# Weights loaded and folded in the stage that checks the edges' order

## The diff under test

ScalarE's queue now issues the weight loads, from the start of the order stage, in two lots. The transposes and the folding of the weights, and four of the eight relation products, move to the order stage, ahead of the product that gives the flag. The padded edge rows stay in SBUF, and the layout stage casts them as they are; they are read again only after a sort. The zero stores and the store of the relation weights stay in the layout stage, but are awaited at the end of SyncE's list in sums; their buffers live on in a holder `first`, closed behind sums with a barrier of its own. GpSimd sets two of the zeroed buffers that VectorE set.

```diff
+        first = ExitStack()
+        f_sb, _, f_sem, _ = tools(nc, first, "first")
+        rows_i = f_sb("rows_i", [HALF, 4, 2, P], I32)
+        rsel = f_sb("rsel", [P, 4])
+        wraw = f_sb("wraw", [P, 7, P])
+        w2raw = f_sb("w2raw", [OUT, 2, HID])
+        ws_sb = f_sb("ws_sb", [IN, OUT])
+        coeff_sb = f_sb("coeff_sb", [N_REL, N_BASES])
+        coeffT = f_sb("coeffT", [N_BASES, N_REL])
+        basis_sb = f_sb("basis_sb", [N_BASES, IN * OUT])
+        rw_sb = f_sb("rw_sb", [N_REL, IN * OUT])
+        zeros = f_sb("zeros", [P, 2048])
+        s_zeroed, s_rw_out = f_sem("s_zeroed"), f_sem("s_rw_out")
+        BASIS = 4
...
+                    eng.wait_ge(s_back, 16 * 3 * (E_TILES // 28))
+                    for n, table in enumerate((src_table, dst_table, typ_table, dst_next)):
+                        for h in range(2):
+                            eng.dma_start(rows_i[:, n, h, :], table[h * HALF:(h + 1) * HALF]).then_inc(s_again, 16)
+                    eng.wait_ge(s_again, 16 * 8)
+
+            @block.scalar
+            def _(eng):
+                for d, s in ((coeff_sb[:], coeff), (basis_sb[:], basis.rearrange("b i o -> b (i o)")),
+                             (w2raw[:, 0, :], Wl2), (w2raw[:, 1, :], Wr2), (ws_sb[:], self_weight)):
+                    eng.dma_start(d, s).then_inc(s_soon, 16)
+                eng.wait_ge(s_zero, 2)
                 for d, s in ((wraw[:, 0, 0:IN], Wr0), (wraw[:, 0, IN:], Wl0), (wraw[:, 1, 0:IN], Wr0),
                              (wraw[:, 2, IN:], Wr0), (wraw[:, 3, :], Wr1), (wraw[:, 4, :], Wl1),
-                             (w2raw[:, 0, :], Wl2), (w2raw[:, 1, :], Wr2), (ws_sb[:], self_weight),
-                             (coeff_sb[:], coeff), (basis_sb[:], basis.rearrange("b i o -> b (i o)")),
+                             (bias_row[:], bias.partition_broadcast(P)),
                              (Ws2[0:IN, 0:OUT], self_weight), (Ws2[IN:P, OUT:], self_weight),
                              (b2_pair[0:IN], b2.rearrange("(p a) -> p a", a=1)),
                              (b2_pair[IN:P], b2.rearrange("(p a) -> p a", a=1)),
-                             (b2_row[:], b2.partition_broadcast(P)), (bias_row[:], bias.partition_broadcast(P)),
+                             (b2_row[:], b2.partition_broadcast(P)),
                              (G0, g0.rearrange("(p a) -> p a", a=1)), (BE0, be0.rearrange("(p a) -> p a", a=1)),
                              (B0, b0.rearrange("(p a) -> p a", a=1)), (G1, g1.rearrange("(p a) -> p a", a=1)),
                              (BE1, be1.rearrange("(p a) -> p a", a=1)), (B1, b1.rearrange("(p a) -> p a", a=1))):
                     eng.dma_start(d, s).then_inc(s_weights, 16)
-
+                for c in range(BASIS):
+                    eng.wait_ge(s_basis, c + 1)
+                    eng.activation(rw_sb[:, c * 512:(c + 1) * 512], (pB0, pB1)[c % 2][0:N_REL, :], ACT.Copy).then_inc(s_rw, 1)
+                eng.wait_ge(s_weights, 16 * 18)
...
+            @block.tensor
+            def _(eng):
+                t = Steps(eng, s_pe)
+
+                def product(c):
+                    if c >= 2:
+                        eng.wait_ge(s_rw, c - 1)
+                    eng.matmul((pB0, pB1)[c % 2][0:N_REL, :], coeffT[:], basis_sb[:, c * 512:(c + 1) * 512],
+                               start=True, stop=True).then_inc(s_basis, 1)
+                eng.wait_ge(s_const, 1)
+                eng.wait_ge(s_soon, 16 * 5)
+                for n in range(2):
+                    t.did(eng.transpose(pV[:, n * OUT:(n + 1) * OUT], w2raw[:, n, :], ident[0:OUT, 0:OUT]))
+                t.did(eng.transpose(pV[0:N_BASES, P:P + N_REL], coeff_sb[:], ident[0:N_REL, 0:N_REL]))
+                eng.wait_ge(s_dve, 7)
+                t.did(eng.matmul(pX[:, 0:OUT], idT[:], ws_sb[:], start=True, stop=True))
+                t.did(eng.transpose(pX[0:OUT, P:2 * P], U_h[:, 0:OUT], ident[:]))
+                eng.wait_ge(s_dve, 9)
+                t.did(eng.matmul(pX[:, OUT:2 * OUT], r2cT[:], ws_sb[:], start=True, stop=True))
+                eng.wait_ge(s_weights, 16 * 18)
+                for n in range(4):
+                    t.did(eng.transpose(pW[:, n * P:(n + 1) * P], wraw[:, n, :], ident[:]))
+                t.did(eng.transpose(pL[:, 0:P], wraw[:, 4, :], ident[:]))
+                for c in range(BASIS):
+                    product(c)
+                eng.wait_ge(s_falls, 2)
+                eng.matmul(pF[0:1, 0:1], n_falls[:, 0:1], n_falls[:, 1:2], start=True, stop=True).then_inc(s_summed, 1)
...
+            @block.gpsimd
+            def _(eng):
+                eng.memset(ident[:], 0.0).then_inc(s_pool, 1)
+                eng.iota(rsel[:, 0:1].bitcast(I32), [[0, 1]], base=0, channel_multiplier=1).then_inc(s_pool, 1)
+                eng.memset(wraw[:], 0.0).then_inc(s_zero, 1)
+                eng.memset(Ws2[:], 0.0).then_inc(s_zero, 1)
+                eng.wait_ge(s_pool, 2)
+                eng.affine_select(out=ident[:], in_=ident[:], compare_op=ALU.not_equal, fill=1.0,
+                                  base=0, pattern=[[-1, P]], channel_multiplier=1).then_inc(s_const, 1)
...
+                eng.memset(rows_i[:], 0).then_inc(s_edges, 1)
+                eng.wait_ge(s_edges, 1)
+                eng.memset(rows_i[:, 1:4:2, :, :], PAD_DST).then_inc(s_edges, 1)
+                eng.memset(n_falls[:, 1:2], 1.0).then_inc(s_falls, 1)
+                eng.memset(ones[:], 1.0).then_inc(s_ones, 1)
+                eng.memset(eps_col[:], LN_EPS).then_inc(s_ones, 1)
+                eng.memset(zeros[:], 0.0).then_inc(s_ones, 1)
+                t = Steps(eng, s_dve)
+                eng.wait_ge(s_pe, 3)
+                eng.wait_ge(s_const, 1)
+                t.did(eng.tensor_copy(W2_msg[:], pV[:, 0:P]))
+                t.did(eng.tensor_copy(coeffT[:], pV[0:N_BASES, P:P + N_REL]))
+                t.did(eng.tensor_reduce(mean_c[:, 0:1], pV[:, OUT:P], AX.X, ALU.add))
+                t.settle()
...
+                eng.wait_ge(s_pe, 11)
+                for n, w in enumerate((W0, W0_top, W0_bot, Wr1T)):
+                    t.did(eng.tensor_copy(w[:], pW[:, n * P:(n + 1) * P]))
+                t.did(eng.tensor_copy(Wl1T[:], pL[:, 0:P]))
+                eng.wait_ge(s_loaded, 16 * 9)
+                eng.wait_ge(s_next, 32)
+                eng.tensor_tensor(falls[:], rows_i[:, 1], rows_i[:, 3], ALU.is_gt).then_inc(s_count, 1)
+                eng.wait_ge(s_count, 1)
+                eng.tensor_reduce(n_falls[:, 0:1], falls[:], AX.XY, ALU.add).then_inc(s_falls, 1)
+                eng.wait_ge(s_summed, 1)
+                eng.tensor_copy(any_fall[:], pF[0:1, 0:1]).then_inc(s_flag, 1)
...
+        with ExitStack() as ctx:
+            sb, psum, sem, ring = makers = tools(nc, ctx, "layout")
+            rows_f = sb("rows_f", [HALF, 4, 2, P])
+            p = [psum(f"p{i}") for i in range(6)]
+            s_set, s_dve, s_pe = sem("s_set"), sem("s_dve"), sem("s_pe")
+            s_basis, s_rw = sem("s_basis"), sem("s_rw")
+            block = ctx.enter_context(nc.Block())
+
+            @block.sync
+            def _(eng):
                 for a in (agg0, agg1, agg2):
...
-                eng.wait_ge(s_rw, 8)
+                eng.wait_ge(s_rw, 8 - BASIS)
                 eng.dma_start(rel_weights.rearrange("r i o -> r (i o)"), rw_sb[:]).then_inc(s_rw_out, 16)
-                eng.wait_ge(s_zeroed, 16 * (3 + n))
-                eng.wait_ge(s_rw_out, 16)
...
+                        ins = eng.transpose(p[n][:, h * HALF:(h + 1) * HALF], rows_f[:, n, h, :], ident[0:HALF, 0:HALF])
+                ins.then_inc(s_pe, 1)
+                for c in range(BASIS, 8):
+                    if c >= BASIS + 2:
+                        eng.wait_ge(s_rw, c - BASIS - 1)
+                    eng.matmul(p[4 + c % 2][0:N_REL, :], coeffT[:], basis_sb[:, c * 512:(c + 1) * 512],
+                               start=True, stop=True).then_inc(s_basis, 1)
...
+                eng.wait_ge(s_pe, 1)
+                t.did(eng.tensor_copy(src_col[:], p[0][:, 0:E_TILES]))
+                t.did(eng.tensor_copy(dst_col[:], p[1][:, 0:E_TILES]))
+                t.did(eng.tensor_copy(typ_col[:], p[2][:, 0:E_TILES]))
...
                 eng.wait_ge(s_homes, 48)
+                eng.wait_ge(s_zeroed, 16 * (3 + -(-u_by_rel.shape[0] // P * (OUT + 1) // 2048)))
+                eng.wait_ge(s_rw_out, 16)
...
+        first.close()
```

More of the change, by code:

```diff
@@ L338, in gnn_program @@
     dst_next = dst_flat[1:E_ROWS + 1].rearrange("(t c) -> t c", c=P)
[L342 to L470, removed]
-                    eng.wait_ge(s_free, t + 1)
-                    eng.tensor_copy(rank_i[:, slot, :], rank[:]).then_inc(s_staged, 1)
-                    eng.tensor_copy(edge[:, slot, :].unsqueeze(2), col_i[:, :, bass.ds(t, 1)]).then_inc(s_staged, 1)
-                    eng.wait_ge(s_staged, 2 * t + 2)
-                loop(eng, E_TILES, 2, count)
@@ L514, in gnn_program @@
         eps_col = keep("eps_col", [P, 1])
```

(180 more changed lines are left out.)

83 lines of the change are left out of this document (8 added, 75 removed).

## The computation

```python
def sage_conv(x, src, dst, Wl, Wr, b):                 # 64 -> 128 -> 128 -> 64, batch norm and ReLU between
    agg = segment_sum(x[src], dst) / max(degree, 1)
    return agg @ Wl.T + x @ Wr.T + b
x = layernorm(x + three_sage_layers(x, src, dst, ...))
rel_weight = einsum('rb,bio->rio', coeff, basis)       # 32 relations from 30 bases, 64 x 64 each
out = segment_sum(x[src] @ rel_weight[edge_type], dst) / max(degree, 1)
x = layernorm(x + out + x @ self_weight + bias)
```

## Baseline

| what | value |
|---|---|
| profiled execution | 2873.77 us, span 2872.1 us |
| busy share of the span | PE 91%, DVE 65%, POOL 60%, ACT 51% |
| 140 to 300 us (in sums): PE busy | 144.02 of 160.00 us |
| 300 to 450 us (in sums): PE busy | 139.31 of 150.00 us |
| layout: cast of the edge rows (DVE, L621) | 0.69 us |
| layout: weight transposes (PE, L588 to L592) | 40.56 to 42.42 us |
| layout: eight edge transposes (PE, L597) | 1.57 us |
| layout: copy of one relation product (ACT, L698) | 0.59 us |
| layout: 23 weight loads issued (SyncE's queue, L566) | 25.69 to 38.29 us |
| stores of zeros to u_by_rel, issued 39.28 to 47.63 us | 7 of 1024.0 KB, 1 of 242.0 KB |

### One profiled run, no edit

One profiled execution on the slowest core, in us unless ns is written; L12 is line 12 of the kernel. 1 busy time (PEld: TensorE's weight loads), 2 busy tenths in 40 slices (PEclk: granted clock), 3 DMA queues, 4 the chain that ended last, 5 costly groups with the idle time before them and its releaser, 6 DMA issues. The chain is left out here.

```text
span 2872.1 us, 57806 instructions
## 1 busy us (share of the span) xinstructions
PE 2601.3 (91%) x15133; PEld 1973.0 (69%) x15133; DVE 1864.0 (65%) x6542; ACT 1460.0 (51%) x5646; POOL 1709.2 (60%) x1824
## 2 busy tenths in 40 slices
PE   2898999879999998999889999899999999999991
PEld 1786878774555554444368888677777778888891
DVE  2656555654555554333468888678888878888870
ACT  0111111115555554444334444389999997777730
POOL 0877757744434432777577777444444427777776
PEclk9999999999999999999989999899999999999955
DMA  4675858664555554768677777434444444443330
GB/s 149 182 220 149 220 152 219 185 172 142 162 165 155 160 166 126 204 211 233 194 221 233 228 233 229 151 93 117 114 115 114 113 96 117 119 119 107 100 96 21
DMA packets 488097, 452.58 MB, mean 158 GB/s; under 512 B 167578, under 2 KB 381561, under 8 KB 486931
## 3 DMA queue, kind: packets, MB, share of 16 engines
q1 hardware_dynamic: 316593, 287.04, 33.2%
q10 hardware_dynamic: 116448, 101.58, 11.6%
q0 software_dynamic: 54848, 61.56, 10.2%
HBM read 287.20 MB, written 163.96 MB: 157 GB/s over the span
## 5 line engine op out<-in xcount | busy, mean ns | idle before, releaser
L2373 POOL DMA_INDIRECT tail_A<-agg,tail_ue x228 | 218.6, 959 | 252.2 <-DMA tail_ue<-u_by_rel 186.5
L1349 POOL DMA_INDIRECT layer_Z<-agg,layer_idx x196 | 186.6, 952 | 276.2 <-DMA layer_Z<-x_src 227.5
L875 ACT ACTIVATE sums_xT<-sums_pRel,b_pair 128x256 f32<-128x256 f32 x196 | 92.6, 473 | 477.4 <-PE sums_pRel L939 461.1
L1474 DVE BATCH_NORM_STATS2 statD<-layer_pH 128x512 f32 (+1 forms) x196 | 136.6, 697 | 218.9 <-PE layer_pH L1374 218.9
L858 POOL DMA_INDIRECT sums_Z<-in_x,sums_dst_i x196 | 204.5, 1043 | 81.8 <-issue 61.4
L1786 PEld LDWEIGHTS tail_pU<-U_h,tail_dh 128*128 128x128 f32 x1568 | 236.7, 191 | 20.5
L2385 POOL DMA_INDIRECT tail_M<-msg_by_rel,rel_pos x196 | 188.0, 959 | 98.7 <-issue 57.3
L2030 POOL DMA_INDIRECT u_by_rel<-layer_ue,rel_pos x196 | 197.2, 1006 | 69.9 <-issue 62.3
L1786 PE MATMUL tail_pU<-U_h,tail_dh 128*128 128x128 f32 x1568 | 238.4, 275 | 0.0
L1782 PE MATMUL tail_pU<-U_x,tail_xT 128*128 128x256 f32 (+1 forms) x784 | 234.3, 381 | 0.0
L2397 POOL DMA_INDIRECT out<-tail_M,out_idx x196 | 196.7, 1004 | 62.5 <-issue 61.5
(11 more groups left out here) (377 smaller groups left out, 7146.6 us busy)
## 6 DMA issues: line engine op xcount, KB each, us to landing
layer_run_dst_tile<-dst_flat SPq DMA_DIRECT2D x98, 256.0 KB
h_dst<-bn_h SPq DMA_DIRECT2D x98, 256.0 KB
sums_xd<-in_x SPq DMA_DIRECT2D x195, 128.0 KB
xT_dense<-sums_xT ACTq DMA_DIRECT2D x195, 128.0 KB
layer_xT<-xT_dense SPq DMA_DIRECT2D x195, 128.0 KB
out<-tail_o SPq DMA_DIRECT2D x195, 128.0 KB
tail_xT<-xT_dense ACTq DMA_DIRECT2D x187, 128.0 KB
sums_run_dst_tile<-dst_flat SPq DMA_DIRECT2D x49, 256.0 KB
```

The source lines that it names most:

```text
L1349: eng.indirect_dma_start(Z[:, slot, j, IN:P], None, agg0, bass.IndirectOffsetOnAxis(ap=idx[:, slot, j:j + 1], axis=0))\
L2373: eng.indirect_dma_start(A[:, slot, j, :], None, agg2, bass.IndirectOffsetOnAxis(ap=ue[:, slot, j, OUT:].bitcast(I32), axis=0))\
```

## On the chip

New time over old: 0.9895, so faster.

The changed kernel takes 2841.04 us (median of 5 runs, 2840.69 to 2844.45) where the kernel before takes 2872.41: a ratio of 0.9895, 95% interval 0.988 to 0.991, 31.4 us less. The profiled executions are 2840.82 and 2873.77 us.

What follows compares the result with a forecast made beforehand. It took waiting to bound the two short stages ahead of sums, and TensorE to bound sums. First product 25.4 us earlier, about 1 us back for a barrier: 24 us, 2872.4 to 2848 us, range 2842 to 2857.

Steps and rivals of the forecast that it cites:

- The opening, to be 29 us shorter: Order and layout stages ahead of sums: 33.7 us less in layout, 4.8 us back in order; sums opens 29 us earlier.
- The new layout stage: Cast and transposes about 2.3 us, four products 6.9, a copy and the barrier: about 11.8 us where the old took 45.5.
- The flag: Order stage: transposes (1.5 us) and four products (6.9) ahead of its product move it from 19.8 to near 24.5 us.
- the last weights: Order stage: ScalarE's queue issues its loads from about 0.6 us; 23 took 12.6 before, so the last lands near 15.
- The zero stores hold the loads of sums back: Start of sums: 7.4 MB of stores run from 26.7 to about 47 us; first product near 51, 25.4 saved, not 29.
- TensorE is over 90% busy, so its start sets its end: Sums stage: TensorE's first product, near 51 us instead of 76.45, was to carry its 25.4 us through to the end.
- the failed rule: Sums stage: TensorE is over 90% busy there, so its start was taken to set its end.
- The extra barrier, about 1 us: Behind the sums stage: one more barrier, taken to cost about 1 us.
- The strongest way to the other side: Sums: zero stores hold back loads, gathers and their stores longer, TensorE's clock falls, about 30 us lost, 2878; slower 0.01.

## Looking back

### Why the prediction was right in its direction and too small

It named 2848 us, range 2842 to 2857; measured were 2841.04, 1 us below the range, and a gain of 31.4 us instead of 24.

The main cause of the gain: the two opening stages are 27.9 us shorter (the sums stage opens at 39.48 us instead of 67.42), GpSimd's gathers of rows of x start that much earlier (41.05 instead of 68.99), and TensorE can't get through the first 16 of the 49 groups of sums faster than the gathers bring their rows. Its sums of the sixteenth group start 174.8 us behind the first gather in both kernels.

Two runs show it. The kernel before with the sums stage's first loads held back, so that TensorE began it 10.0 us later and the gathers as before, took 2871.7 us, ratio 0.9993 (0.9981 to 1.0006). The changed kernel with the zero stores awaited in layout again, so that the gathers began 12.4 us later and TensorE only 0.6 us, took 2859.05 us instead of 2841.04. In both, the sums of the sixteenth group start 174 us behind the first gather.

- The opening, to be 29 us shorter: right within 1.1 us, it is 27.9. The new layout stage was put at 11.8 us from its opening to the first load of sums and took 12.1 (27.37 to 39.48). The flag (whether the targets fall anywhere, which closes the order stage) was put at 24.5 and came at 25.13: the last weights landed at 16.7 us, not near 15, and TensorE's transposes and four products (7.03 us) stand between them and the flag. The edge lists came later too (the count of falls began at 21.84 instead of 18.52 us), with ScalarE's queue loading beside SyncE's, but that work ended ahead of the products.
- The zero stores hold the loads of sums back: right in kind, too small in size. TensorE's first product was put at 51 us, a loss of 3.6 us of the opening; it came at 60.05, a loss of 11.5. The loads did not land at once behind the zeros: one issue took 7.78 us in the full queue, and the tables could be used only at 56.28 us, with the stores over at about 50.
- "TensorE is over 90% busy, so its start sets its end": this step failed. By it, a first product 16.4 us earlier, less 1 us for the barrier, gives a gain of some 15 us. The last product of sums came 32.1 us earlier. The busy share hid a slower partner: between the second and the sixteenth group the gathers took 155.9 us in the changed kernel, where TensorE took 139.0. In the kernel before the gathers led TensorE by only 7.5 us at its first product. It ran into them at the fifth group, idled 6.61 us and worked at half the clock until about 136 us. In the changed kernel the 11.5 us that TensorE lost to the zeros made the lead 19.0 us, and it never waited for a gather.
- That 2841 lies near 2848 is in part luck. The measured start of TensorE, put into the failed rule, would have lowered the gain from 24 to 15 us; that its start did not count raised it to 31. The two errors, 9 and 16 us, go opposite ways.
- The extra barrier, about 1 us: from the last instruction of sums to the first load of the next stage it is 1.8 us instead of 1.4, so 0.4.
- The strongest way to the other side (stores that starve the sums stage, TensorE pausing at a fallen clock) did not happen here, as TensorE waited before its first product and not in the middle. It can be had in a smaller size: with the zeros behind the first two groups' loads, the first product came at 47.3 us, but TensorE then waited for its dense rows in the second group, its clock was at half from 68 to 92 us, it idled 10.3 us ahead of the third, and the kernel took 2849.47 us, 8 us more than the changed one.

In the profiles the gain is 33.0 us: 27.9 of the opening, 4.2 inside sums counted from the first gather, 1.4 in the stages behind, less 0.5 between the last table product and the next stage, most of it the barrier. Some 3.3 of the 4.2 come behind the sixteenth group, where TensorE in the kernel before idled 1.03 us and worked at a clock of 0.57 from 244 to 252 us; the changed kernel did neither. The stall of the fifth group is not among them: it was made up by the sixteenth. How much each part of the new opening gives was read from the timeline and not tried one by one.

What stays open: the kernel with the zeros awaited in layout is 10.7 us slower than the changed one in the profiles and 18 us in the medians. Holding the first loads back less, so that TensorE alone began 5.6 us later, cost 0.25% (2877.43 us, interval 0.12 to 0.38%), as if its start did count, though the trace shows the last product 1.9 us earlier. Seven of the eight executions of the first and five of the ten of the second lose 6 to 12 us against the profiled one, and no trace here caught where. What makes single gather issues take 1.9 to 2.7 us, again and again, isn't shown either.

### What to carry to other kernels

A busy share of 90% doesn't say that an engine sets the end of its stage. Compare the time that each stream needs for the same groups, with the held issues counted in, and look how the lead of the slower one shrinks. A delay of the engine that would catch up with a slower stream is free as long as it still catches up. A delay of the slower stream is paid nearly in full (gathers 12.4 us later, last product 10.8 later). Stores queued ahead of a stage's first loads cost less than the same stores in the middle of its work, where the engine has to wait and its clock falls.

### What the runs showed of the hardware

- A comparison on VectorE with both inputs in SBUF (128x6272, f32, 6.69 us) held the issue of a gather on GpSimd for 6.33 us in the kernel before and 7.44 in the changed one, instead of 0.94. With the comparison cut in eight parts no issue took over 2.8 us, but more of them were long: 14 over 1.3 us up to the sixteenth group instead of seven, together 18.2 us more than usual instead of 13.0. The Trainium skill, "SBUF — State Buffer", SBUF: two separate sides, tells of a port pair that VectorE and GpSimd share, one blocking the other for a whole instruction. The trace agrees in that the held issue ended behind the comparison, 0.85 us after it (123.93 and 123.08 us).
- After an idle time of 6.6 to 7.1 us in the middle of dense work TensorE's granted clock was at 0.50 for about 8 us (128 to 136 us in the kernel before); the same 20 products took 4.50 instead of 2.34 us. In the kernel before it also stood at 0.57 on average from 244 to 252 us, after an idle time of only 1.03 us.
- An issue on SyncE's queue took 7.78 us behind 7.4 MB of stores; the same load took 0.56 us in the kernel before. Four loads of dense rows took 10.56 us to issue with the zeros behind two groups, instead of 2.6.
